# GpSimd's residual sums and ones columns are spread between the scales of the first feed-forward layer, and it makes the variance's last three steps

### What is the reference?

```python
x = x + 0.5 * ffn(layernorm(x), W_fc, ln_w, ln_b, W_proj)
x = x + attention(layernorm(x), wq, bq, wk, bk, wv, bv, wo, bo)   # 16 heads of 8, rotary, softmax over 2048 keys
x = x + 0.5 * ffn(layernorm(x), W_fc, ln_w, ln_b, W_proj)

def ffn(x, W_fc, ln_w, ln_b, W_proj):
    h = gelu(x @ absmean(W_fc).T)            # 512 hidden features
    h = (h - mean(h)) * rsqrt(var(h) + eps) * ln_w + ln_b
    return h @ absmean(W_proj).T
```

### Which lines change?

The ones columns move from ahead of the residual sums to behind the fourth hidden scale. The residual sums, four in a row before, now stand between the scales. The variance's square, difference and maximum move from VectorE to GpSimd, with a semaphore (h_step) between them in place of the drains; they write msq4, and VectorE waits for the scale before it overwrites mean2 and var4. The power also waits for the update before it, which reads rsh. The second layer's scales go through the same two functions.

```diff
             def hidden_scale(p, c):
-                pool.wait_ge(h_var, c + p * NC + 1)
-                g.tensor_tensor(rsh[:, :], var4[:, :], half_neg[:, :], ALU.pow).then_inc(h_rs, 1)
+                n = c + p * NC
+                pool.wait_ge(h_var, n + 1)
+                g.tensor_tensor(msq4[:, :], mean2[:, :], mean2[:, :], ALU.mult).then_inc(h_step, 1)
+                pool.wait_ge(h_step, 3 * n + 1)
+                g.tensor_tensor(msq4[:, :], var4[:, :], msq4[:, :], ALU.subtract).then_inc(h_step, 1)
+                pool.wait_ge(h_step, 3 * n + 2)
+                g.tensor_scalar(msq4[:, :], msq4[:, :], 4.0 * LN_EPS, None, ALU.max).then_inc(h_step, 1)
+                pool.wait_ge(h_step, 3 * n + 3)
+                if n:
+                    pool.wait_ge((x1_ready, y_ready)[(n - 1) // NC], (n - 1) % NC + 1)
+                g.tensor_tensor(rsh[:, :], msq4[:, :], half_neg[:, :], ALU.pow).then_inc(h_rs, 1)
+
+            def ones_columns():
+
+                g.memset(Vx[:, :, 0:NH * VW].rearrange("p t (h n) -> p t h n", n=VW)[:, :, :, HD:VW], 1.0)
+                g.memset(Vx[:, :, NH * VW:VCOLS], 1.0).then_inc(v_set, 1)
 
             for c in range(NC):
                 ln_scale(0, c, c)
-            g.memset(Vx[:, :, 0:NH * VW].rearrange("p t (h n) -> p t h n", n=VW)[:, :, :, HD:VW], 1.0)
-            g.memset(Vx[:, :, NH * VW:VCOLS], 1.0).then_inc(v_set, 1)
             pool.wait_ge(wbar_ready, 2)
-            for c in range(NC):
-                residual(0, c)
             hidden_scale(0, 0)
+            residual(0, 0)
+            residual(0, 1)
             ln_scale(1, 0, 0)
             hidden_scale(0, 1)
+            residual(0, 2)
             ln_scale(1, 1, 1)
+            residual(0, 3)
             hidden_scale(0, 2)
             ln_scale(1, 2, 2)
             hidden_scale(0, 3)
+            ones_columns()
             ln_scale(1, 3, 3)
...
                 o = results(n % 2)
                 dve.wait_ge(pr_ready, n + 1)
+                if n:
+                    dve.wait_ge(h_rs, n)
                 v.tensor_scalar(by_bank(mean2[:, :]), o[:, :, :, D], 2.0 / H, None, ALU.mult)
-                v.tensor_scalar(by_bank(var4[:, :]), o[:, :, :, D + 1], 4.0 / H, 4.0 * LN_EPS, ALU.mult, ALU.add)
-                dve.drain()
-                v.tensor_tensor(msq4[:, :], mean2[:, :], mean2[:, :], ALU.mult)
-                dve.drain()
-                v.tensor_tensor(var4[:, :], var4[:, :], msq4[:, :], ALU.subtract)
-                dve.drain()
-                v.tensor_scalar(var4[:, :], var4[:, :], 4.0 * LN_EPS, None, ALU.max).then_inc(h_var, 1)
+                last = v.tensor_scalar(by_bank(var4[:, :]), o[:, :, :, D + 1], 4.0 / H, 4.0 * LN_EPS, ALU.mult, ALU.add)
+                last.then_inc(h_var, 1)
```

More of the change, by code:

```diff
@@ L252, in macaron @@
         h_var = sem("h_var")
+        h_step = sem("h_step")
         h_rs = sem("h_rs")
```

### Where does the old version spend its time?

The page is one execution under the profiler, slowest core; times in us unless marked ns, Lnnn a source line. Parts: engine busy times, 40 slices in busy tenths (PEclk is TensorE's granted clock), DMA queues, the critical chain, the costliest instruction groups (busy, mean ns, idle before and its releaser), DMA issues.

```text
span 738.9 us, 17558 instructions
## 1 busy us (share of the span) xinstructions
PE 710.3 (96%) x6819; PEld 241.5 (33%) x6823; DVE 687.1 (93%) x876; ACT 628.5 (85%) x1190; POOL 277.6 (38%) x560
## 2 busy tenths in 40 slices
PE   6999989999999999999999999999999999999994
PEld 3764312232222222222222222222222222224383
DVE  6989999999999999999999999999999999996373
ACT  4555429999999999999999999999999999999842
POOL 3636433454554552443323222232222222325221
PEclk9999999999999999999999999999999999999998
DMA  7003110000110110110000000000000000000001
GB/s 228 7 1 91 38 33 2 4 4 26 25 26 25 26 26 25 26 41 5 4 5 4 5 3 5 19 4 5 4 4 6 5 6 22 6 6 5 5 22 38
DMA packets 25264, 15.52 MB, mean 21 GB/s; under 512 B 14150, under 2 KB 23174, under 8 KB 24918
## 3 DMA queue, kind: packets, MB, share of 16 engines
q1 hardware_dynamic: 12684, 10.71, 5.3%
q0 software_dynamic: 10016, 3.02, 2.3%
q10 hardware_dynamic: 2480, 0.66, 0.5%
HBM read 9.41 MB, written 3.31 MB: 17 GB/s over the span
## 4 chain that ended last, share of the span: by engine, by line
PE 75%; DVE 17%; issue 3%; ACT 1%; DMA 1%; POOL 1%; SPq 0%; DVEq 0%; POOLq 0%; ACTq 0%
PE ps L1397 33%; PE ps L1382 20%; DVE mh L896 14%; PE ps L1361 13%; PE ps L1236 3%; PE ps L1295 2%; PE ps L1312 2%; DVE xn L709 1%; DMA X<-in_L_attn_x_dram 1%; PE ps L1412 1%; PE ps L1333 1%; PE ps L1247 1%; PE ps L1302 0%; ACT ring L1190 0%; ACT ring L1049 0%
## 5 line engine op out<-in xcount | busy, mean ns | idle before, releaser
L896 DVE TENSOR_REDUCE mh<-ps 128x2 f32<-128x1024 f32 x512 | 585.5, 1210 | 5.6 <-PE ps L1361 5.6
L1190 ACT ACTIVATE ring<-ps 128x512 f32<-128x512 f32 x1024 | 550.6, 600 | 25.5 <-PE ps L1382 10.8
L1397 PE MATMUL ps<-ring,Vx 128*32 128x256 f32 x4096 | 324.5, 391 | 0.9 <-ACT outT L1198 0.9
L1382 PE MATMUL ps<-QT,KT 51*128 51x512 bf16 x1024 | 212.7, 386 | 2.5 <-DMA QT<-mrow 1.0
L1361 PE MATMUL ps<-KT,QT 48*128 48x512 bf16 x1024 | 204.1, 380 | 1.8 <-DVE mh L896 1.2
L1397 PEld LDWEIGHTS ps<-ring,Vx 128*32 128x32 f32 x4096 | 81.9, 108 | 172.8 <-ACT ring L1190 156.5
L1382 PEld LDWEIGHTS ps<-QT,KT 51*128 51x128 bf16 x1024 | 52.3, 92 | 220.5 <-ACT ring L1190 204.8
L633 POOL DMA_DIRECT2D rope<-outT x80 | 43.0, 543 | 157.5 <-ACT outT L1198 149.6
L622 POOL DMA_DIRECT2D QT<-mrow x128 | 71.3, 562 | 43.7 <-DVE mrow L913 39.1
L610 POOL TENSOR_TENSOR mp<-zeros,top 128x8 bf16<-128x8 f32 x32 | 6.3, 198 | 161.6 <-DVE top L904 161.6
L1361 PEld LDWEIGHTS ps<-KT,QT 48*128 48x128 bf16 x1024 | 50.0, 94 | 38.1 <-issue 11.2
(11 more groups left out here) (136 smaller groups left out, 366.3 us busy)
## 6 DMA issues: line engine op xcount, KB each, us to landing
rope<-rope_tables SPq DMA_DIRECT2D x2, 1024.0 KB, 7.1
QT<-mrow SPq DMA_DIRECT2D x128, 0.8 KB
QT<-mrow POOLq DMA_DIRECT2D x128, 0.8 KB, 1.7
rope<-outT POOLq DMA_DIRECT2D x80, 8.0 KB, 1.7
rope<-outT SPq DMA_DIRECT2D x80, 8.0 KB
q_bounce<-XB SPq DMA_DIRECT2D x3, 384.0 KB, 2.6
QT<-q_bounce SPq DMA_DIRECT2D x18, 64.0 KB
QT<-q_bounce POOLq DMA_DIRECT2D x18, 64.0 KB, 3.3
```

What stands on the lines that cost most here:

```text
L896: v.tensor_reduce(mh[:, g % 2, :, q, kb], ps[:, bank:bank + 2, :], AX.X, ALU.max)\
L1190: a.activation(ring[:, n % PRING, :], ps[:, exp_bank(n), :], ACT.Exp, scale=SCALE).then_inc(p_ready, 1)
L1382: t.matmul(ps[:, exp_bank(n), :], KT[rows, j, kt * P:(kt + 1) * P], QT[rows, j, c * CS:(c + 1) * CS], start=True, stop=True).then_inc(b_re ...
L1397: mm = t.matmul(ps[r:r + 32, PO, 0:QH], Vx[:, kt, col:col + 32], ring[:, (2 * n + h) % PRING, half * QH:(half + 1) * QH], start=(kt == 0), ...
```

### How long did it take before?

| | |
|---|---|
| time, median of 3 runs | 744.17 us (742.76 to 744.44) |
| the profiled execution | 740.75 us, span 738.9 us |
| TensorE busy | 710.3 us (96%) |
| VectorE busy | 687.1 us (93%) |
| ScalarE busy | 628.5 us (85%) |
| GpSimd busy | 277.6 us (38%) |
| chain that ended last | TensorE 75%, VectorE 17%, issue 3% |

### Did it help?

The kernel now needs 0.51% more time.

The changed kernel takes 747.77 us (745.73 to 749.32, 5 runs), the kernel before beside it 744.44 us (742.76 to 744.66, 5 runs). The ratio is 1.0051, with a 95% interval of 1.0033 to 1.007: slower by 0.5%. The time is outside the predicted range. The profiled execution took 745.73 us with a span of 743.8 us. Single executions of one kernel differ by several us (the kernel before took 739.26 to 746.19 us beside the experiments), so that the two profiles show where the change costs time, and the medians how much: the profiled executions lie 4.98 us apart (745.73 and 740.75), the medians 3.33 us.

The account below looks back on a forecast made before the run. The long middle of alternating VectorE row maxima and TensorE products was taken as untouched, only beginning earlier or later. Terms of -1.0 + 1.0 + 0.1 us summed to about nothing: 744.0 us expected, range 742.3 to 746.0.

Parts of the forecast that it names:

- the predicted range: Whole kernel: 742.3 to 746.0 us; chances: faster by over 0.2% 0.26, within 0.2% 0.50, slower by over 0.2% 0.24.
- the sum: Whole kernel: the prediction's terms, -1.0 + 1.0 + 0.1 us, about nothing.
- the gain and the loss of the change: Earlier first update, -1.0 us, against ones columns delaying ScalarE's copies before the placement products, +1.0 us.
- The expected gain of 1.0 us: First update at about 33.5 instead of 34.68 us; TensorE wins back at most its 1.08 us idle before 39.73.
- The ones columns were sized about right: After the fourth scale, columns end at about 60.4 us; ScalarE's copies wait and the gain is used up, +1.0 us.
- The strongest way to the other side: Ones columns at 58 to 60 us stretch VectorE's update and cuts by 2 us; middle starts later: 746 us.
- the long middle: Between about 66 us and the last 30 us, row maxima and products alternate: untouched, can only begin earlier or later.
- the last variance costs a little more: Kernel's end: five steps of 0.95 us become 0.2 on VectorE and 0.84 on GpSimd: some 0.1 us longer.

### Why was the prediction wrong?

**The main cause was not in the sum.** The prediction said that the gain and the loss of the change cancel, at 744.0 us; the kernel took 747.77 us, 1.0051 of the time before (1.0033 to 1.007). VectorE's program has a wait for all four residual sums ahead of its first rotary products, because these overwrite X, which the sums read. Before the change the sums had ended at 32.38 us and the wait cost nothing. The change puts the fourth behind GpSimd's scale of the second chunk's layernorm, which can't begin before VectorE has made that chunk's statistics at 42.2 us. The sum ends at 44.85 us, and the rotary products start at 44.93 after 2.71 us of idle. The square sums of the third chunk stand behind them, and TensorE idles 2.84 us for those. With that wait alone relaxed from four sums to two before the first two products, and GpSimd's order unchanged, the kernel took 743.94 us against 744.01 us of the kernel before (ratio 1.0004, 0.999 to 1.0018). With the fourth sum moved forward instead it took 744.78 us beside 743.28 us (1.0013, 0.9994 to 1.0031). So this wait, with what follows from it, is the cause of the loss. The step that failed is the reading of the residual sums as load on GpSimd alone: they were followed to the update of their own chunk, but not to the other place that waits for their semaphore.

**The lower clock went with it, and its share isn't known.** Behind the idle time TensorE's granted clock fell to 0.59 and 0.55 in two stretches of 2 us, which is mostly 1.2 instead of 2.4 GHz, and four expansions took 3.58 us instead of 1.88. The prediction had no term for this. In the trace its direct share is 1.79 us: counted from the first update, TensorE's sums of squares of the third chunk start 3.01 us later than before the change, and the products behind the four expansions 4.80 us later. With twelve products put into the idle time these expansions took 1.88 us again, but the clock fell to 0.57 between 68 and 72 us instead, and the kernel took 746.81 us (1.0062): no gain shown. Over the eight kernels that were run beside the kernel before, the loss goes with the clock and not with the idle time alone. In the profiled executions of four the clock fell between the first update and the first maximum of a whole group of rows: the changed kernel, and the changed kernel with the ones columns back in front, with the variance's steps back on VectorE, and with the idle time filled. These have the ratios 1.0049 to 1.0065. In the other four it did not fall there, and they have 1.0004 to 1.0013, also the one in which TensorE idled 1.76 us. This is one profiled execution of each kernel, and no run took the clock's fall away alone: that most of the loss is the clock is suggested and not shown. That the gate follows how busy the array has lately been is stated by the Trainium skill, "TensorE: Matmul & The Clock Gate", section "What's actually happening". The traces agree as far as they go: of the kernels with 1.8 to 2.8 us of idle at this place, three had the lower clock right behind it and one had not, and those with under 0.8 us of idle there, or with the idle filled, had none.

**The expected gain of 1.0 us was not there.** The prediction counted on an earlier first update, from GpSimd's three steps of 0.28 us, a power of 1.0 and a residual sum of 1.25. Counted from VectorE's WpC operation, which is ahead of all that was changed, the update came after 14.35 us instead of 14.51: 0.16 us sooner, not 1.2. The scalings of the fourth chunk were indeed freed (1.11 instead of 4.55 us), and the prediction was right that TensorE didn't need them. But the square sums of VectorE, 30.09 to 32.32, now run beside GpSimd's steps: the maximum took 0.72 us, where that of the next chunk took 0.23, and the power 1.49 us, where 1.0 had been counted although the trace before the change already had 1.39 beside the same square sums. These two are 1.0 us more than was counted, which is all of the gain, and the update stood idle 1.41 us for its residual sum, which the change had put behind the power. TensorE's idle before the transposes of the next layer stayed at 1.08 us. The contention had moved from VectorE's steps to GpSimd's and hadn't gone. The Trainium skill, "GPSIMD Engine Reference", section "Key points", has GpSimd share its SBUF interfaces with VectorE and contend with VectorE's instructions of two SBUF inputs; the square sums have two, and the rows agree.

**The ones columns were sized about right, but the time doesn't show them.** The prediction gave them 1.0 us. TensorE's idle before the placement products is 1.32 us. With the columns back in front this idle is gone and the placement products start 1.37 us sooner after the first update (31.47 instead of 32.84), but VectorE's first row maximum only 0.23 us sooner (36.06 instead of 36.29) and the first maximum of a whole group 0.77 us. The time was 748.37 us (1.0065) against 747.77 (1.0051): nothing gained. So TensorE's start there is not what the row maxima hang on alone.

**The strongest way to the other side was the wrong one.** It had the ones columns stretch VectorE's work at 58 to 60 us by 2 us. The update beside them took 1.12 us (63.52) and the rotary sum behind it 0.68 us, as elsewhere. The reading behind it was right for another operation: with the columns back in front, and no residual sum beside them, the four scalings of the fourth chunk took 2.62 us instead of 1.11.

**Right were two smaller steps:** the long middle only begins later (586.68 us against 586.72 between two marks), and the last variance costs a little more through GpSimd, 0.19 us where 0.1 was said. Also, the variance's steps on GpSimd alone are near zero in sum: with the fourth residual sum and the ones columns both put back forward, the kernel took 743.20 us against 743.28 (1.0007, 0.9994 to 1.0021).

**What stays open:** why the clock fell in one kernel and not in another behind the same idle time. With the fourth residual sum made late in the kernel before, and nothing else, VectorE idled 2.69 us and TensorE 1.76 us, the clock stayed full, and the kernel took 743.88 us (1.0011, 0.9994 to 1.0028). With the variance's steps put back on VectorE in the changed kernel TensorE idled 1.78 us, the clock fell, and the ratio was 1.0049. Another part of the difference is known: in the first of the two the first update came 1.00 us sooner than before the change, counted from VectorE's WpC operation, so that up to the first maximum of a whole group only 1.26 us were lost. Taking the wait away from the changed kernel brought about 3 us (ratio 1.0051 to 1.0004 or 1.0013).

### What carries over to other kernels?

When an operation is moved to a later place in its engine's program, look up every wait on the semaphore that it raises, and the count that each waits for. A wait for "all" of something that used to be done long before is free until the order changes, and then it can cost up to the whole distance; here its count was also higher than the data needed. Where the profile says "issue" for idle time of two or three us, the program's waits at that place and the ends of the other engines' operations (44.85 and 44.93 us here) name the releaser.

### What did the runs show of the hardware?

- Here work that was moved away from a contended stretch met contention where it landed. GpSimd's power of 128x4 elements took 1.0 us alone and 1.49 us beside VectorE's square sums, and three square sums took 2.21 us alone and 3.12 us beside a residual sum of GpSimd, which itself took 1.67 instead of 1.27. GpSimd's ones columns stretched four scalings from SBUF from 1.11 to 2.62 us, but not the update, which reads PSUM (1.12 us), nor a sum of two inputs in SBUF (0.68 us).
- TensorE's lower clock comes in different places of the same stage from kernel to kernel. Behind the start of the row products, at 110 to 120 us, it came in some profiles and not in others: the way from the first group maximum to the last expansions took 586.7 us without it and up to 588.5 us with it (103.66 to 692.19 in the kernel with both moves undone). A difference of 1 to 2 us between the spans of two single executions is therefore no sign of a change.
- The row of the granted clock can miss a low stretch: in the kernel with the late residual sum alone it is 1.00 from 8 to 16 us, while the first four expansions at 12.11 us took 3.75 us, which took 1.95 us in the kernel after. The durations of like operations have to be read beside it.
